# A 1-core fused network: a key floor moved from POOL to ACT, an output bias added later, and four token rows formed earlier

## The chip, the cores and the metric

The kernel runs on one core of a Trainium2 chip. The metric is the device time of one execution in microseconds. The engines are PE (TensorE: matmuls and transposes), DVE (VectorE), ACT (ScalarE), POOL (GpSimd) and SP (SyncE, which issues DMAs). Each engine works off its own list of instructions in order; semaphores order the engines among themselves.

## The reference, cut to what matters

Sixteen samples have 126 tokens each (49 from image patches, 77 from text) of width 192. All is in float32. The layers that the change touches, in their order, are:

```
h = embedding of patches and words
h = h + kernel_attention(layernorm(h)) # features exp(u - diag - stab) + 1e-4 for keys and queries
      x1 = x + attention; out = x1 + gelu_mlp(layernorm(x1)) + b2
h = h + switch_network(layernorm(h))   # 8 routes, top 1, exact gelu
h = h + causal_attention(layernorm(h)) # rotary, causal softmax
h = h + standardised_attention_and_mixture(layernorm(h))
```

The number 1e-4 that is added to each exponential is the floor of the features. `b2` is the bias of the small network's output, one number for each of the 192 columns.

## The kernel before

Every list of instructions is written out by hand, engine by engine. The 16 samples go in groups of four (G = 4, NG = 4).

**Kernel attention** (about 52 to 208 us) runs as a software pipeline of slots, one sample further in each. In a slot PE makes the key features of sample s+1, the context of sample s (keys times values, L1373, which needs the floored keys `ek` of sample s), the query features of s+1 (L1384), outputs (L1400) and transposes for the samples behind. ACT takes the exponential of the key features into `ek` (L1082), copies the context into `cb` (L1086, L1087), takes the exponential of the query features (L1090) and makes copies and norms of later samples. POOL, for each sample, adds the attended rows to `x1` (L331), adds the bias to the residual `stream` (L332), adds the two (L336), adds the floor to the 768 key features (`features_floor`, L359), and then makes the gains and squares of the sample that is four slots ahead (`kernel_tokens`, L342, L348, L353). Before some of these stand POOL's powers for whole groups (L311). DVE reduces, normalises and forms the maxima that end in `kdiag` (L598, L599), on which PE waits in every slot (L1379).

**Gelu and switch network** (208 to 408 us) run in five network slots: slot s makes the gelu network of group s and the switch network of group s-1. The sum of the gelu network waits for the semaphore `f_sum`, which POOL raises when the bias and the attention are in `stream`. The fifth slot (s = NG) has no gelu network; instead the first pieces of the causal attention stand between the parts of the last group's switch network, in the order: transposes of the group's rows (L1464), `causal_slot(-4)`, the encoder (L1499), `causal_slot(-3)`, the logits, `causal_slot(-2)`, the routes, then the four hidden chunks (L1525, L1529) and the outputs (L1540, L1541). On PE `causal_slot(-4)` is the pair of transposes (L1694) of the first causal token row, which waits for `a_xs`. On DVE the slot begins with the rotation of the first sample (L855 to L858) and goes on to the routing.

**POOL before the causal attention**: a loop over the groups g takes the power for the gelu group g (L311) and, from g = 1 on, the power for the switch group g-1 (`inverse_deviation`, L279). Only behind that loop does it form the first causal rows (`attention_tokens`, L289):

```
for g in range(NG):
    raw_power(NG + g)
    if g > 0:
        inverse_deviation(T, G, G * (g - 1))
pool.wait_ge(S("rstd_ready"), rs[0])
for s in range(-5, FILL):
    causal_slot(s)
```

The last power of the loop (g = 3) waits for the variance of the third group, which DVE makes at the end of the fourth network slot, behind that group's sums (L797).

The causal attention, the standardised attention (to about 685 us) and the mixture (to the end) follow; the change does not touch them.

Of the kernel before, what the change touches and what calls it, by code (L numbers as in the profile page):

```python
# [14 lines left out]
ALU = mybir.AluOpType  # L15
ACT = mybir.ActivationFunctionType
AX = mybir.AxisListType

B = 16
TI = 49  # L20
TT = 77
T = TI + TT
# [12 lines left out]
FILL = -1  # L35
M = 64
F = 768
# [4 lines left out]
G = 4  # L42
GT = G * T
NG = B // G
# [15 lines left out]
def program(nc, p1, tokw, tok_b, ids, types, word_emb, type_emb, rows_in, text_in, eps_in, vecs, favor_in, f_w1, f_b1, f_w2,  # L60
            enc_w, sw_w, x_w1, x_b1, x_w2, x_b2, a_w, g_w, gate_w, gate_bias, m_w1, m_b1, m_w2, m_b2, gamma,
            rope, ident_in, centre_in, same_in, causal_in, expand_in, iota_in, out):
    with ExitStack() as ctx:
        def sb(name, shape, dt=F32):
            return ctx.enter_context(nc.sbuf_tensor(name, shape, dt))
# [8 lines left out]
        stream = sb("stream", [T, B, D])  # L74
        x1w = sb("x1", [T, B, D + 1])
        x1 = x1w[:, :, 0:D]
        vec = sb("vec", [T, 9, D])
        ident = sb("ident", [128, 128])
# [16 lines left out]
        gsign = sb("gsign", [T, 1])  # L95
        gabs = sb("gabs", [T, 1])
        gneg = sb("gneg", [T, 1])
        w_f = sb("w_f", [128, 3, 2 * M])
        w_f1 = sb("w_f1", [128, NH, FP, 128])
        w_fb1 = sb("w_fb1", [128, FC])  # L100
# [56 lines left out]
        ek = fbuf[0:T, 0:2 * F].rearrange("p (u s m) -> p u s m", u=2, s=2)  # L157
# [45 lines left out]
        def S(name):  # L203
            if name not in sems:
                sems[name] = sem(name)
            return sems[name]
# [45 lines left out]
        def inside(k):  # L252

            return not isinstance(k, int) or 0 <= k < B

        @block.gpsimd
        def _(pool):
# [16 lines left out]
            rs = [0]  # L274

            def inverse_deviation(P, n, lo=0):
                rs[0] += 1
                pool.wait_ge(S("var_ready"), rs[0])
                nc.gpsimd.tensor_tensor(rstd[0:P, lo:lo + n], var[0:P, lo:lo + n], halves[0:P, 0, 0:n], ALU.pow).then_inc(S("rstd_ready"), 1)  # L279
# [47 lines left out]
            def kernel_residual(k):  # L327

                pool.wait_ge(S("f_at"), k + 1)
                pool.wait_ge(S("f_x1"), k + 1)  # L330
                nc.gpsimd.tensor_tensor(x1[:, k, :], x1[:, k, :], at[:, 0, :], ALU.add).then_inc(S("f_x1sum"), 1)  # L331
                nc.gpsimd.tensor_tensor(stream[:, k, :], stream[:, k, :], vec[:, V_FB2, :], ALU.add).then_inc(S("pool_step"), 1)  # L332
                steps[0] += 1
                pool.wait_ge(S("f_x1sum"), k + 1)
                pool.wait_ge(S("pool_step"), steps[0])
                nc.gpsimd.tensor_tensor(stream[:, k, :], stream[:, k, :], x1[:, k, :], ALU.add).then_inc(S("f_sum"), 1)  # L336

            def kernel_tokens(k):

# [12 lines left out]
                    pool.wait_ge(S("f_ss"), k - 1)  # L352
                nc.gpsimd.tensor_tensor(sq[:, k % 2, :].rearrange("p (h d) -> p h d", d=HD), padded, padded, ALU.mult).then_inc(S("f_sq"), 1)  # L353

            def features_floor(k):

                pool.wait_ge(S("f_ekexp"), k + 1)
                keys = ek[:, k % 2].rearrange("p s m -> p (s m)")
                nc.gpsimd.tensor_tensor(keys, keys, feps[0:T].to_broadcast([T, F]), ALU.add).then_inc(S("f_ek"), 1)  # L359

            def kernel_slot(s):
                if s % G == 1 and 0 < (s + 7) // G < NG:
                    raw_power((s + 7) // G)
                if s % G == 3 and 0 < (s + 5) // G < NG:
                    emb_power((s + 5) // G)
                if s % G == 2 and inside(s - 6):
                    mid_power((s - 6) // G)
                if inside(s - 1):
                    kernel_residual(s - 1)
                if s % G == 3 and 0 < (s + 5) // G < NG:  # L370
                    second_power((s + 5) // G)
                if inside(s + 1):
                    features_floor(s + 1)
                if inside(s + 4):
                    kernel_tokens(s + 4)

# [3 lines left out]
            pool.wait_ge(S("vec_in"), 16)  # L380
            for s in range(-4, B + 3):
                kernel_slot(s)
            pool.wait_ge(S("tok_mm"), NG)
            nc.gpsimd.memset(pads, 0.0).then_inc(S("pool_const"), 1)
            pool.wait_ge(S("pool_const"), 8)
# [3 lines left out]
            for g in range(NG):  # L389
                raw_power(NG + g)  # L390
                if g > 0:
                    inverse_deviation(T, G, G * (g - 1))
            pool.wait_ge(S("rstd_ready"), rs[0])
            for s in range(-5, FILL):
                causal_slot(s)
            for s in range(FILL, B + 2 + LEAD):
                if s == G - 1:
                    inverse_deviation(T, G, B - G)
# [632 lines left out]
        def _(act):  # L1031
# [45 lines left out]
            def kernel_slot(s):  # L1077
                if inside(s + 4):
                    second_norm(s + 4)
                if inside(s + 1):  # L1080
                    act.wait_ge(S("f_kmm"), s + 2)
                    nc.scalar.activation(ek[:, (s + 1) % 2], bank[0:T, 1:3, 0:6 * M], ACT.Exp).then_inc(S("f_ekexp"), 1)  # L1082
                if inside(s):
                    act.wait_ge(S("f_ctx"), s + 1)
                    ctxs = bank[:, 3, 0:6 * 2 * PAD].rearrange("p (j n) -> p j n", n=2 * PAD)
                    nc.scalar.copy(cb[0:64, :, 0:PAD], ctxs[0:64, :, 0:PAD])  # L1086
                    nc.scalar.copy(cb[64:128, :, PAD:2 * PAD], ctxs[64:128, :, PAD:2 * PAD]).then_inc(S("f_cb"), 1)  # L1087
# [124 lines left out]
            def standard_slot(s):  # L1212
# [15 lines left out]
                if inside(s + 1):  # L1228
                    take_shifted("g", s + 1)

            act.wait_ge(S("weights_in"), 16 * NW)
            for s in range(NG + 1):
                network_slot(s)
# [22 lines left out]
        def _(pe):  # L1256
# [287 lines left out]
            def network_slot(s):  # L1544
# [5 lines left out]
                    gelu_hidden(s, 1)  # L1550
                if s == NG:
                    pe.wait_ge(S("pool_const"), 11)
                    causal_slot(-4)
                if s > 0:
                    encode(s - 1)
# [370 lines left out]
```

## Time and profile before

| | |
|---|---|
| median of 3 timed runs | 1007.74 us (1004.57, 1007.74, 1010.19) |
| profiled execution | 1010.41 us, of which the span from the first to the last instruction is 1008.4 us |
| busy in the span | PE 92%, weight loads 68%, DVE 45%, ACT 33%, POOL 24% |
| mean granted TensorE clock | 0.929 of full speed |

A busy share is the union of an engine's instructions over the span. PE's share says little alone, because its instructions take about twice as long in the stretches in which the granted clock is at 0.50. The granted clock knows two levels here, 1.00 (2.4 GHz) and 0.50 (1.2 GHz); a value between them is a mean over a stretch that has both.

### The profile page before, as it was taken

The page shows a single profiled execution, that of the slowest core. Times are in us where ns is not written, and L with a number is a line of the kernel's source. Part 1 is how long each engine was busy: PE and PEld are TensorE (multiplying, and loading weights), DVE is VectorE, ACT ScalarE, POOL GpSimd, SP SyncE. Part 2 cuts the span into 40 slices and gives each one's busy share as a digit, 9 for nine tenths or more (in the row PEclk, how much of TensorE's full clock was granted, in tenths as well). Part 3 has the DMA queues.
Part 4 walks back from the last instruction along what each step waited for, and adds up shares of the span by engine and source line. Part 5 has one row for each costly group of instructions (what it writes and reads, how often), then busy time and mean ns, then how long its engine had stood idle before and what let it go on. Part 6 is the DMA issues. An engine that isn't in the chain of part 4 may idle for free.

```text
span 1008.4 us, 18091 instructions
## 1 busy us (share of the span) xinstructions
PE 927.5 (92%) x7536; PEld 684.8 (68%) x7536; DVE 454.0 (45%) x1362; ACT 333.1 (33%) x619; POOL 237.1 (24%) x243
## 2 busy tenths in 40 slices
PE   5989988979999879899998999997599999999995
PEld 5968767746566544677776777875376777767673
DVE  3675677634442421556663565563222421521313
ACT  0234444523233121255544445443121313222311
POOL 7155466620000020133423432330100000000000
PEclk9989988999999955799999999995599999999998
DMA  9560000000000000000000000000000000000000
GB/s 282 161 227 11 2 2 1 2 1 1 0 1 1 1 0 1 1 2 2 2 2 1 2 2 1 2 1 2 1 1 1 17 1 1 16 1 2 16 1 15
DMA packets 8557, 19.75 MB, mean 20 GB/s; under 512 B 3026, under 2 KB 5969, under 8 KB 8222
## 3 DMA queue, kind: packets, MB, share of 16 engines
q1 hardware_dynamic: 6258, 16.77, 5.1%
q0 software_dynamic: 1088, 1.09, 0.5%
q8 instruction: 60, 0.98, 0.4%
q10 hardware_dynamic: 1132, 0.76, 0.3%
q14 instruction: 19, 0.16, 0.1%
HBM read 17.20 MB, written 1.55 MB: 19 GB/s over the span
## 4 chain that ended last, share of the span: by engine, by line
PE 55%; issue 33%; DVE 7%; POOL 2%; ACT 1%; DMA 1%; SPq 0%; POOLq 0%; DVEq 0%; ACTq 0%
PE bank L1679 6%; PE bank L1525 4%; PE bank L1261 4%; PE bank L1443 3%; PE bank L1455 3%; PE bank L1540 3%; PE bank L1616 3%; PE bank L1604 2%; PE bank L1654 2%; PE bank L1630 2%; PE bank L1674 2%; PE bank L1340 2%; PE bank L1264 2%; PE bank L1661 1%; PE bank L1329 1%
## 5 line engine op out<-in xcount | busy, mean ns | idle before, releaser
L1491 PEld LDWEIGHTS bank<-w_m,work 128*126 128x126 f32 x768 | 124.2, 188 | 9.7 <-issue 9.7
L1491 PE MATMUL bank<-w_m,work 128*126 128x192 f32 x768 | 129.3, 328 | 0.0
L1483 PE MATMUL bank<-xt,w_m 64*128 64x504 f32 x576 | 129.1, 597 | 0.0
L1247 ACT ACTIVATE work<-bank,w_mb 128x504 f32<-128x504 f32 x96 | 60.1, 677 | 193.1 <-PE bank L1483 193.1
L1483 PEld LDWEIGHTS bank<-xt,w_m 64*128 64x128 f32 x576 | 54.9, 190 | 61.7 <-issue 61.7
L981 DVE SCALAR_TENSOR_TENSOR work<-bank,pe_,work 126x192 f32<-126x192 f32 x64 | 23.7, 413 | 152.2 <-PE bank L1491 152.0
L408 POOL TENSOR_TENSOR rstd<-var,halves 126x4 f32<-126x4 f32 x4 | 4.0, 1008 | 282.0 <-DVE var L443 282.0
L304 POOL TENSOR_TENSOR zstd<-zvar,halves 126x12 f32<-126x12 f32 x16 | 36.6, 2287 | 96.2 <-DVE zvar L927 96.2
L298 POOL TENSOR_SCALAR_AFFINE_SELECT work<-work 126x1512 f32<-126x1512 f32 x16 | 24.5, 1533 | 134.0 <-ACT work L1183 134.0
L1183 ACT ACTIVATE work<-bank 126x1512 f32<-126x1512 f32 x32 | 45.8, 1431 | 13.0 <-PE bank L1616 13.0
L1261 PE MATMUL bank<-p_sb,work 128*128 128x196 f32 x192 | 38.0, 350 | 10.2 <-DVE work L487 10.2
L1173 ACT COPY work<-bank 128x378 f32<-128x378 f32 x32 | 15.2, 475 | 92.4 <-PE bank L1630 92.4
L1679 PE MATMUL bank<-w_a,xt 96*126 96x192 f32 (+1 forms) x128 | 41.1, 447 | 2.3 <-ACT xt L1202 2.3
L1261 PEld LDWEIGHTS bank<-p_sb,work 128*128 128x128 f32 x192 | 33.1, 199 | 11.8 <-issue 10.5
L875 DVE RECIPROCAL rden<-bank 126x12 f32<-126x12 f32 x32 | 7.4, 233 | 74.5 <-PE bank L1661 74.5
L1443 PE MATMUL bank<-xt,w_f 64*128 64x504 f32 x144 | 35.2, 622 | 6.0 <-ACT work L1075 4.7
L1525 PE MATMUL bank<-seam,w_x 96*128 96x504 f32 x64 | 37.7, 719 | 2.1 <-issue 2.1
L1679 PE MATMUL bank<-w_g,seam 97*126 97x192 f32 (+1 forms) x128 | 37.4, 414 | 0.3 <-ACT work L1174 0.3
L869 DVE TENSOR_REDUCE smax<-bank 126x6 f32<-126x756 f32 x32 | 30.2, 943 | 15.2 <-PE bank L1604 15.2
L1654 PE MATMUL bank<-work,vpad 126*32 126x126 f32 x768 | 29.2, 288 | 3.8 <-DVE stream L882 2.1
L1455 PE MATMUL bank<-w_f,work 128*126 128x192 f32 x192 | 32.7, 328 | 0.0
L311 POOL TENSOR_TENSOR rawrstd<-rawvar,halves 126x4 f32<-126x4 f32 x8 | 8.8, 1098 | 100.8 <-DVE rawvar L520 100.8
(276 smaller groups left out, 1793.6 us busy)
## 6 DMA issues: line engine op xcount, KB each, us to landing
w_m<-m_w SPq DMA_DIRECT2D x2, 2304.0 KB, 20.4
work<-tokw SPq DMA_DIRECT2D x3, 960.0 KB, 8.3
p_sb<-p SPq DMA_DIRECT2D x3, 768.0 KB, 17.9
out<-stream SPq DMA_DIRECT2D x4, 378.0 KB
w_f<-f_w SPq DMA_DIRECT2D x2, 576.0 KB
vec<-vecs SPq DMA_DIRECT2D x1, 850.5 KB
p_sb<-p SPq DMA_DIRECT2D x3, 256.0 KB, 9.5
w_x<-x_w SPq DMA_DIRECT2D x2, 384.0 KB
```

The lines of the kernel that those rows point to most:

```text
L304: nc.gpsimd.tensor_tensor(zstd[:], zvar[:], halves[:, 1, 0:HEADS], ALU.pow).then_inc(S("g_std"), 1)
L1183: nc.scalar.activation(prt[:, k % 2], bank[0:T, 0:QB, 0:SB], ACT.Exp, scale=HD ** -0.5 if n == "a" else 1.0).then_inc(S(n + "_p"), 1)
L1247: nc.scalar.activation(hid[:, f, :], bank[:, 2 + 4 * (pair % 2) + f % 2, 0:GT], ACT.Relu, bias=w_mb1[:, e, f:f + 1]).then_inc(S("n_hid"), 1)
L1261: return mm(bank[:, 5 if k == 1 else 4, 0:G * TI], w[:, 0:TA], grid[:, :, dy:dy + 7, dx:dx + 7], start=first, stop=last, skip_group_check= ...
L1443: ins = mm(bank[:, 2 + h, 0:GT], w_f1[halves_of(h), c, p, :], xt3[halves_of(h), c, :], start=(c == 0), stop=(c == NH - 1))
L1455: ins = mm(bank[0:T, 4 + pair, i * D:(i + 1) * D], hid[:, f, t * T:(t + 1) * T], w_f2[:, f, :], start=(f == 0), stop=(f == FC - 1))
L1483: ins = mm(bank[:, 2 + 4 * (pair % 2) + h, 0:GT], w[rows, c, p, :], xt3[rows, c, :], start=(c == 0), stop=(c == NH - 1))
L1491: ins = mm(bank[0:T, 4 + t // 2, t % 2 * D:(t % 2 + 1) * D], hid[:, f, t * T:(t + 1) * T], w[:, f, :], start=(f == 0), stop=(f == FC - 1))
L1525: ins = mm(bank[:, hidden_bank(k, c), 0:GT], w_x1[:, h, c * 128:(c + 1) * 128], xtg[0:KC, h, :], start=(h == 0), stop=(h == NK - 1))
L1540: mm(y, xhid[:, c, t * T:(t + 1) * T], w_x2[:, c, :], start=(c == 0), stop=False)
L1654: ins = mm(bank[PAD * j:PAD * j + PAD, 6, cols], vpad[:, (k + (n == "g")) % VB, QB * c + j, :], prt[:, k % 2, j, cols], start=True, stop=True)
L1679: ins = mm(out_, tokens[0:rows, c, :], w[0:rows, c, col:col + width], start=(c == 0), stop=(c == NK - 1))
```

## The change

It has five edits. On ACT a second activation (Identity with the bias `feps` = 1e-4) follows each key exponential in place and raises `f_ek`; POOL's `features_floor` goes. On POOL the residual becomes two additions instead of three, and the 16 bias additions are made one after another behind the last kernel slot (`second_bias`). Also on POOL, the first four causal rows are formed inside the loop over the groups, at g = 2, behind the power of the second group; they wait for `n_xs`, since the buffer `xs` is the gelu network's until then. On PE `causal_slot(-4)` waits for the third group's sums (`x_sum`), since its bank holds that group's outputs until DVE has read them. On ACT a one-element Gelu into a new tile `spare` stands behind the last kernel slot.

```
-                nc.gpsimd.tensor_tensor(stream[:, k, :], stream[:, k, :], vec[:, V_FB2, :], ALU.add).then_inc(S("pool_step"), 1)
-                steps[0] += 1
                 pool.wait_ge(S("f_x1sum"), k + 1)
-                pool.wait_ge(S("pool_step"), steps[0])
-                nc.gpsimd.tensor_tensor(stream[:, k, :], stream[:, k, :], x1[:, k, :], ALU.add).then_inc(S("f_sum"), 1)
+                nc.gpsimd.tensor_tensor(stream[:, k, :], stream[:, k, :], x1[:, k, :], ALU.add).then_inc(S("f_x2sum"), 1)
+            def second_bias(k):
+                pool.wait_ge(S("f_x2sum"), k + 1)
+                nc.gpsimd.tensor_tensor(stream[:, k, :], stream[:, k, :], vec[:, V_FB2, :], ALU.add).then_inc(S("f_sum"), 1)
...
-                if inside(s + 1):
-                    features_floor(s + 1)
...
             for s in range(-4, B + 3):
                 kernel_slot(s)
+            for k in range(B):
+                second_bias(k)
...
                 if g > 0:
                     inverse_deviation(T, G, G * (g - 1))
+                if g == 2:
+                    pool.wait_ge(S("n_xs"), 2 * NG)
+                    pool.wait_ge(S("rstd_ready"), rs[0])
+                    for s in range(-5, FILL):
+                        causal_slot(s)
             pool.wait_ge(S("rstd_ready"), rs[0])
-            for s in range(-5, FILL):
-                causal_slot(s)
...
                     nc.scalar.activation(ek[:, (s + 1) % 2], bank[0:T, 1:3, 0:6 * M], ACT.Exp).then_inc(S("f_ekexp"), 1)
+                    act.wait_ge(S("f_ekexp"), s + 2)
+                    nc.scalar.activation(ek[:, (s + 1) % 2], ek[:, (s + 1) % 2], ACT.Identity, bias=feps[0:T, 0:1]).then_inc(S("f_ek"), 1)
...
+            nc.scalar.activation(spare[:], ident[0:1, 0:1], ACT.Gelu)
             act.wait_ge(S("weights_in"), 16 * NW)
...
                     pe.wait_ge(S("pool_const"), 11)
+                    pe.wait_ge(S("x_sum"), G * (NG - 1))
                     causal_slot(-4)
```

## Rows read from the trace of the kernel before

**Rows 1.** The page: granted TensorE clock in 40 equal slices of the span, in tenths.

```profile
PEclk9989988999999955799999999995599999999998
```

**Rows 2.** Windows: length, busy (instructions) of PE, PEld, DVE, ACT, POOL; clock, DMA.

```profile
52.00:208.50 156.50, 140.07 (x1404) 114.42 (x1403) 102.95 (x325) 71.05 (x146) 90.43 (x118) 0.92 0.11 39
...
348.90:408.30 59.40, 50.35 (x113) 27.41 (x112) 12.47 (x41) 9.47 (x16) 7.01 (x7) 0.54 0.00 0
```

**Rows 3.** Timeline of the fifth network slot: start, us, engine, line, [idle before <-releaser].

```profile
348.96 1.39 DVE L797 SCALAR_TENSOR_TENSOR stream<-bank,pmax,stream 126x192 f32<-126x192 f32 x4 [7.24 <-PE bank L1541]
...
352.62 1.01 POOL L279 TENSOR_TENSOR rstd<-var,halves 126x4 f32<-126x4 f32 x1 [17.27 <-DVE var L443]
...
354.90 0.63 PE L1694 MATMUL bank<-ident,xs 126*96 126x126 f32 x2 [4.98 <-POOL xs L289]
355.45 3.62 PE L1499 MATMUL bank<-seam,w_enc 96*64 96x504 f32 x4
...
364.71 0.62 DVE L855 TENSOR_TENSOR work<-bank,ropes 126x192 f32<-126x192 f32 x2 [12.17 <-PE bank L1679]
...
376.31 3.70 PE L1525 MATMUL bank<-seam,w_x 96*128 96x504 f32 x4 [2.15 <-issue]
```

**Rows 4.** The same lines at either clock: windows, then timeline.

```profile
332.00:348.85 16.85, 16.85 (x60) 9.00 (x59) 5.93 (x18) 2.73 (x4) 1.01 (x1) 1.00 0.00 1
...
376.30:408.25 31.95, 31.93 (x60) 16.71 (x60) 2.72 (x4) 2.72 (x4) 0.00 (x0) 0.50 0.00 1
...
318.05 1.91 PE L1499 MATMUL bank<-seam,w_enc 96*64 96x504 f32 x4
...
359.45 1.49 PE L1679 MATMUL bank<-w_a,xt 96*126 96x192 f32 x4
...
420.71 0.82 PE L1679 MATMUL bank<-w_a,xt 96*126 96x192 f32 x4
```

**Rows 5.** Timeline where the gelu network begins, ACT and PE.

```profile
211.41 1.28 ACT L1075 ACT_TABLE_LOAD   x1 [3.36 <-PE bank L1443]
...
214.11 4.38 PE L1443 MATMUL bank<-xt,w_f 64*128 64x504 f32 x12 [2.78 <-ACT work L1075]
...
219.92 2.81 PE L1443 MATMUL bank<-xt,w_f 64*128 64x504 f32 x12 [1.44 <-ACT work L1075]
```

**Rows 6.** Groups of POOL and ACT in the kernel attention (52 to 208.5 us).

```profile
L359 POOL TENSOR_TENSOR fbuf<-fbuf,feps 126x768 f32<-126x768 f32 x16 | 24.3, 1519 | 5.9 <-ACT fbuf L1082 5.9
...
L332 POOL TENSOR_TENSOR stream<-stream,vec 126x192 f32<-126x192 f32 x15 | 8.9, 592 | 0.0
...
L1082 ACT ACTIVATE fbuf<-bank 126x768 f32<-126x768 f32 x16 | 12.9, 804 | 14.2 <-PE bank L1340 14.2
...
L1056 ACT ACTIVATE x<-stream,embback,embrstd 126x192 f32<-126x192 f32 x16 | 8.8, 550 | 0.0
```

**Rows 7.** Timeline and window of one kernel slot, DVE and PE late.

```profile
153.50 0.35 DVE L582 TENSOR_REDUCE ssum<-sq 126x12 f32<-126x192 f32 x1 [1.26 <-POOL sq L353]
...
156.35 0.60 PE L1379 MATMUL bank<-kdiag,ones 12*126 12x12 f32 x2 [2.63 <-DVE kdiag L599]
...
155.90:162.70 6.80, 6.35 (x42) 5.12 (x44) 4.61 (x9) 3.73 (x9) 3.51 (x5) 0.50 0.00 0
```

**Rows 8.** Timeline: POOL's floor and DVE's sum of variances, together and alone.

```profile
195.10 1.47 POOL L359 TENSOR_TENSOR fbuf<-fbuf,feps 126x768 f32<-126x768 f32 x1
195.16 1.43 DVE L516 TENSOR_TENSOR midvar<-midst 126x4 f32<-126x4 f32 x1
...
145.60 0.15 DVE L516 TENSOR_TENSOR embvar<-embst 126x4 f32<-126x4 f32 x1
```

**Rows 9.** Timeline: ACT and PE in a steady slot, and a slot with norms first.

```profile
180.44 0.31 ACT L1086 COPY cb<-bank 64x192 f32<-64x192 f32 x1 [0.67 <-PE bank L1373]
...
181.69 0.80 ACT L1090 ACTIVATE fbuf<-bank 128x756 f32<-128x756 f32 x1 [0.62 <-PE bank L1384]
...
137.08 0.94 PE L1384 MATMUL bank<-xsh,w_f 64*128 64x126 f32 x12 [1.41 <-ACT fbuf L1082]
```

More of the change, by code:

```diff
@@ L97, in program @@
         gneg = sb("gneg", [T, 1])
+        spare = sb("spare", [1, 1])
         w_f = sb("w_f", [128, 3, 2 * M])
@@ L353, in kernel_tokens @@
                 nc.gpsimd.tensor_tensor(sq[:, k % 2, :].rearrange("p (h d) -> p h d", d=HD), padded, padded, ALU.mult).then_inc(S("f_sq"), 1)
[L355 to L359, printed above, removed]
             def kernel_slot(s):
```

## The prediction

> **What bounds the kernel now.** I read the granted clock over the span first. It is full nearly everywhere; the two slices at 5 tenths that begin near 353 us, and the one at 7 behind them, are the deepest hole before the tail of the standardised attention [rows 1]. The windows by stage put it in the fifth network slot: 59.4 us at a mean clock of 0.54, with PE busy for 50.35 of them [rows 2]. So this stage is bound by PE running at its lower level, 1.2 GHz. The timeline shows how it begins: PE goes idle at 349.9, because the first causal row comes from POOL, POOL's rows stand behind its power at 352.62, and that power waits for the third group's variance. The transposes start at 354.90 after 4.98 us idle [rows 3]. From there on every PE line takes about twice its time. The same sixty matmuls of the hidden chunks and outputs take 16.85 us in the fourth slot and 31.95 us here, with hardly a gap in PE, and still the clock rises only within the slice that begins at 403 us [rows 4, 1]. That is what the reader should carry along: once the clock is down, this stage's own work does not bring it up again.
>
> The kernel attention (52 to 208 us) is bound by PE too, at a mean clock of 0.92; POOL is busy for 90.43 of 156.5 us, ACT for 71.05 [rows 2]. ACT has room there; where it is late, it is late in single slots.
>
> **The change part by part.** *First rows ahead of the third group.* POOL makes four rows behind the second group's power, whose variance is older by one network slot. POOL stands idle for 17.27 us in front of the power at 352.62 [rows 3]; four rows of 192 columns, each surely under the 1.52 us of its 768-column addition [rows 6], take at most 6.1 us, so they lie in idle time. Without that cover they would push the third group's power back by as much. What PE waits for next is its own new wait: the third group's sums, whose last ends at 348.96 + 1.39 = 350.35 [rows 3]. Behind that wait on PE stand the encoder and all that follows, but nothing that could have run earlier, since the transposes stood there already. The start moves from 354.90 to about 350.4: 4.5 us.
>
> Then the clock. Between the transposes and the first rotation (354.90 to 364.71, [rows 3]) PE has the encoder, one value projection and one query-key projection. At the full clock the encoder takes 1.91 instead of 3.62 us and the value projection 0.82 instead of 1.49 [rows 3, 4]; the query-key projection has twice the columns, so about 1.3 us less. Together 3.7 us, if the clock holds so far. I take that it does, because the idle time left in that piece is short: two hand-overs to ACT.
>
> Behind it the rotation on DVE, the routing and the second rotation leave PE idle, at the full clock more than now: the wait in front of the first hidden chunk alone is 2.15 us at the low clock [rows 3], and DVE's and ACT's own times there do not shrink. In this trace waits of that size came with a fall: 2.63 us in front of 156.35, with the window 155.90 to 162.70 wholly at 0.50 [rows 7], and 2.78 us in front of 214.11 [rows 5], where the twelve matmuls take 4.38 instead of 2.81 us. So I take that the clock falls between the first and the second rotation and stays down for the hidden chunks and outputs, which then repeat the times of before. The Trainium skill's page "TensorE: Matmul & The Clock Gate", section "Why this matters for your kernels", speaks against that: throughput drops come from long idle gaps between bursts of matmuls. By that rule this change takes out the one long gap and the clock would hold, which is the first rival below. The trace agrees as to the 4.98 us, but also shows falls behind waits half as long. Term: 4.5 + 3.7 = 8.2 us. Bounds: 4.5 (it falls at once) and 28.5, worked out at the first rival.
>
> *The one-element Gelu.* ACT is idle for 3.36 us in front of the table load at 211.41, and the load's 1.28 us stand between PE's first hidden pair and the Gelu that frees the bank [rows 5]. Moved into the idle time, PE's wait of 2.78 becomes 1.5 us, which is close to the 1.44 in front of 219.92, behind which the clock was full. So the second pair takes 2.81 instead of 4.38. Term: 1.28 + 1.57 = 2.85; bounds 1.28 and 2.85. Nothing queues behind the new instruction that was ready earlier.
>
> *The bias behind the kernel attention.* Sixteen additions of 0.59 us [rows 6], about 10 us, now run from about 213 to 223 us on POOL. The first reader, the first sums of the gelu network, needs two samples' additions, which come first, and PE's outputs, which follow the third hidden pair's end at 219.92 + 2.81 = 222.7 [rows 5]. Hidden; without that cover each addition would cost its 0.59.
>
> *The floor on ACT.* POOL loses 1.52 us (L359) and 0.59 us (L332) in every slot [rows 6], so a sample's tokens come up to 2.1 us earlier. Where does POOL end a wait? In the slot at 153.50, DVE waits 1.26 us for POOL's squares, so `kdiag` is late and PE idles 2.63 us in front of 156.35, with 6.8 us at 0.50 behind it, of which PE is busy 6.35 [rows 7]. The 1.26 go; if the clock then held, half of the 6.35 would go too (3.2), and I count half of that, 1.6. Term 2.9, bounds 0 and 4.4. POOL's floor also holds DVE: the sum of variances at 195.16 ends with the floor beside it, at 1.43 instead of 0.15 us [rows 8]. Three groups have such moments inside the stage; PE waits directly behind one of them. I count 1.3 once; bounds 0 and 3.9.
>
> Against that stand 16 activations on ACT. The trace has no Identity of 768 columns. From below: the exponential of the same size without a bias operand, 0.80 us. From above: 192 columns with two operands take 0.55; 576 more at 0.80/768 each give 1.15 [rows 6]. I take 1.05, its wait on the exponential included, nearer to the upper end because of the operand and that wait. Behind it queue the copies into `cb` and the query exponential. In a steady slot ACT idles 0.67 us in front of the first and 0.62 in front of the other [rows 9]: 1.29 us hold 1.05, so nothing. Where norms come first and PE already waits for ACT (1.41 us in front of 137.08, [rows 9]), the copies are late and the next transposes with them; I take 0.4 in each of four such slots. Term -1.6, bounds 0 and 16 x 1.05 = -16.8. Kernel attention together: 2.9 + 1.3 - 1.6 = +2.6.
>
> Sum: 8.2 + 2.85 + 2.6 = 13.7 us. Against the profiled execution's 1010.4 that gives 996.7; the median of the three runs lies 2.7 below that execution, so I forecast 994.
>
> **The rivals.** *The clock holds through the whole fifth slot.* Then, besides the 8.2, the work between the rotations loses some 2.7 us, the hidden chunks and outputs 31.95 - 16.85 = 15.1 [rows 4], and the first pieces of the causal attention some 2.5, since a slice with a mean of 7 tenths [rows 1] has 10 to 15 us at half clock, of which 5 lie before 408.25. That is 28.5 in all; with 2.85 and 2.6 the median would be 974 us. For it: the fourth slot runs the same matmuls at 1.00, and the one 4.98 us wait is gone. Against it: the waits of 2.63 and 2.78 us and their falls [rows 5, 7]. The page above would have it so. Chance 0.08.
>
> *The clock falls at once, and the kernel attention gives nothing.* The start still moves by 4.5, the table load gives 1.28, the activations take 1.6: 4.2 us, 1003.5. For it: PE is short of work from the transposes of the routed rows on. Against: 2.6 and 2.78 us waits stood before the falls, here 0.5. The same time comes out if POOL's rows are somehow not there at 350. Chance 0.11.
>
> *ACT becomes the bound of the kernel attention.* If the whole 1.05 us stood on the path in every slot, 16.8 would stand against 8.2 + 2.85: 5.7 us slower, a median of 1013.5. It decides from 0.7 us a slot on. For it: cb and the query exponential queue behind the floor, and PE waits for both. Against: 1.29 us idle in the steady slot [rows 9]. Chance 0.03.
>
> **How the numbers follow.** The forecast has 0.78: the term of 8.2, the gelu term at either bound and a kernel attention between +8.3 (both gains at their bounds, the loss at 0) and -3 (no gain, twice my loss) reach from 988 to 1001, and the spread of the three runs (5.6 us) widens that to 985 and 1002. The rivals have 0.08 (974), 0.11 (1003.5) and 0.03 (1013.5). About 0.5%, some 5 us, is what a measurement of this kernel can tell from no change: faster means below 1002.7, slower above 1012.8. Faster: 0.78 + 0.08 + a third of the second rival, 0.9; same 0.07; slower 0.03. The range from 979 to 1003 leaves out the first rival, the third and half of the second.
>
> **What would show it.** In the profile after: PE's wait in front of the first transposes of the fifth slot about 0.5 us and named by DVE's sums; no POOL wait there; granted clock full up to about that piece's end and 0.50 in the hidden chunks, which take near 32 us (17 if the first rival holds). A table load inside ACT's idle time before the first Gelu, and the second hidden pair near 2.8 us. In the kernel attention one activation of 0.8 to 1.15 us behind each key exponential, POOL about 34 us less busy, and the slot time of a steady slot unchanged. The prediction is wrong if the hidden chunks run at the full clock, if steady kernel slots grow, or if new falls of the clock appear where there were none.

## The result and the profile after

The changed kernel takes 978.65 us in the median of four executions (976.21 to 981.02); the kernel before took 1006.62 beside it (1004.57 to 1010.19). The ratio is 0.972, with a 95% interval from 0.968 to 0.976. The forecast was 994 with a range from 979 to 1003, so the change gave about 28 us where 13.7 were forecast, and the time lies 0.35 us below the range. The profiled execution took 977.34 us with a span of 975.6, against 1010.41 and 1008.4 before. A ratio leaves out executions more than 1.5% above the fastest of the same kernel, which can remove the upper executions of the kernel before, so below, medians, profiles and the mean clock carry the argument.

The granted clock in 40 slices of the changed kernel, which answers to [rows 1], has one slice at 5 tenths and one at 7 in the fifth network slot, where the kernel before has two at 5 and one at 7:

```profile
PEclk9999989999999957999999999997799999999998
```

The timeline of the fifth network slot, which answers to [rows 3] (start, us, engine, line, idle before and its releaser):

```profile
336.94 1.39 DVE L796 SCALAR_TENSOR_TENSOR stream<-bank,pmax,stream 126x192 f32<-126x192 f32 x4 [7.24 <-PE bank L1543]
...
338.43 0.39 PE L1697 MATMUL bank<-ident,xs 126*96 126x126 f32 x2 [0.54 <-issue]
...
338.98 1.91 PE L1501 MATMUL bank<-seam,w_enc 96*64 96x504 f32 x4 [0.16 <-ACT seam L1124]
...
340.60 1.01 POOL L280 TENSOR_TENSOR rstd<-var,halves 126x4 f32<-126x4 f32 x1 [17.24 <-DVE var L442]
...
344.29 0.62 DVE L854 TENSOR_TENSOR work<-bank,ropes 126x192 f32<-126x192 f32 x2 [3.77 <-PE bank L1682]
...
346.02 1.52 PE L1633 MATMUL bank<-ident,p_sb 126*128 126x126 f32 x6 [1.06 <-DVE p_sb L857]
...
350.01 2.89 PE L1682 MATMUL bank<-w_a,xt 96*126 96x384 f32 x4 [0.77 <-ACT xt L1203]
...
355.89 3.70 PE L1527 MATMUL bank<-seam,w_x 96*128 96x504 f32 x4 [2.15 <-issue]
...
372.61 2.93 PE L1542 MATMUL bank<-w_x,fbuf 128*126 128x192 f32 x8
...
376.13 1.57 PE L1542 MATMUL bank<-w_x,fbuf 128*126 128x192 f32 x8
```

The causal transposes are now L1697. PE is idle for 0.54 us in front of them instead of 4.98, and they start 0.10 us behind the end of DVE's sums (336.94 + 1.39). POOL's power at 340.60 now stands behind the rows and holds up nobody. The encoder takes 1.91 us instead of 3.62: the clock is still full there. It falls in the wait of 1.06 us for the first rotation (the transposes L1633 behind it take 1.52 us), and the first hidden chunk takes 3.70 us as before. But four chunks and one block of outputs later, at 376.13, the block takes 1.57 us instead of 2.93: the clock is back.

The windows of the changed kernel say the same (length, busy time and instructions of PE, PEld, DVE, ACT and POOL, then clock, DMA share, GB/s):

```profile
51.00:199.30 148.30, 134.73 (x1404) 110.00 (x1402) 94.66 (x325) 85.13 (x163) 57.30 (x87) 0.97 0.12 41
338.40:355.80 17.40, 12.56 (x44) 7.51 (x44) 8.30 (x32) 6.20 (x12) 3.00 (x3) 0.69 0.00 0
355.85:375.75 19.90, 19.86 (x29) 7.80 (x30) 2.71 (x4) 2.72 (x4) 0.00 (x0) 0.50 0.00 1
375.75:382.25 6.50, 6.49 (x32) 4.83 (x31) 0.00 (x0) 0.00 (x0) 0.00 (x0) 1.00 0.00 0
...
345.15:375.80 30.65, 26.87 (x49) 12.24 (x50) 8.18 (x23) 5.67 (x10) 0.00 (x0) 0.50 0.00 1
...
669.40:696.70 27.30, 15.20 (x83) 9.84 (x83) 7.45 (x23) 2.74 (x6) 2.90 (x1) 0.50 0.00 1
```

Hidden chunks and outputs take 26.4 us (355.85 to 382.25) against 31.95 in [rows 4]. The whole low stretch here is 30.65 us. In the kernel before, the stretches at these two places were 61.4 and 44.4 us:

```profile
353.80:415.20 61.40, 54.72 (x142) 31.11 (x143) 14.26 (x42) 9.29 (x17) 5.93 (x6) 0.50 0.00 0
684.90:729.30 44.40, 28.90 (x200) 19.62 (x202) 12.67 (x38) 7.76 (x13) 4.76 (x2) 0.50 0.00 1
```

Where the 32.8 us between the two spans come from, read by the starts and ends of the same instructions: 1.1 us ahead of the first features; 8.1 in the kernel attention (first features to the gelu network's first matmul, 155.59 to 147.51); 2.85 at the first Gelu; 8.4 from the start of the fifth slot to its first hidden chunk (4.45 of wait, 3.95 behind it); 5.6 in its hidden chunks and outputs; 2.6 in the first slots of the causal attention, which the old low stretch still covered; -1.3 in the standardised attention (a new fall of 3.4 us at 515.8); 5.8 at its end and the start of the mixture, where the low stretch was 17 us shorter; -0.2 to the end.

### The profile page after: what moved, and what is told of

Its sections match the earlier page's. It is cut to its first block, busy times and chain, and to the rows that moved or that the text cites. A ratio compares the mean times of both kernels' runs of the same rounds, so it can differ in the third digit from the quotient of the medians.

```text
span 975.6 us, 18078 instructions
## 1 busy us (share of the span) xinstructions
PE 902.7 (93%) x7536; PEld 668.0 (68%) x7536; DVE 446.3 (46%) x1362; ACT 346.8 (36%) x636; POOL 214.2 (22%) x227
## 4 chain that ended last, share of the span: by engine, by line
PE 55%; issue 33%; DVE 7%; ACT 3%; POOL 1%; POOLq 0%; DVEq 0%; ACTq 0%
PE bank L1682 6%; PE bank L1527 4%; PE bank L1263 4%; PE bank L1445 3%; PE bank L1457 3%; PE bank L1619 3%; PE bank L1542 3%; PE bank L1607 2%; PE bank L1657 2%; PE bank L1342 2%; PE bank L1633 2%; PE bank L1677 2%; PE bank L1664 1%; PE bank L1266 1%; PE bank L1331 1%
## 5 line engine op out<-in xcount | busy, mean ns | idle before, releaser
L1682 PE MATMUL bank<-w_a,xt 96*126 96x192 f32 (+1 forms) x128 | 38.7, 426 | 2.3 <-ACT xt L1203 2.3
L1457 PEld LDWEIGHTS bank<-w_f,work 128*126 128x126 f32 x192 | 31.0, 188 | 0.8 <-issue 0.7
## 6 DMA issues: line engine op xcount, KB each, us to landing
p_sb<-p SPq DMA_DIRECT2D x3, 768.0 KB, 17.2
```

Source lines behind the costliest of these rows:

```text
L1457: ins = mm(bank[0:T, 4 + pair, i * D:(i + 1) * D], hid[:, f, t * T:(t + 1) * T], w_f2[:, f, :], start=(f == 0), stop=(f == FC - 1))
L1682: ins = mm(out_, tokens[0:rows, c, :], w[0:rows, c, col:col + width], start=(c == 0), stop=(c == NK - 1))
```

## The experiments

From here on the *low time* of an execution is twice (1 - mean granted clock) times its span; that holds because the clock has two levels, the lower being half of the upper. For the two profiled executions it gives 143 and 80 us.

Beside these experiments the kernel before ran 54 times, at 991.5 to 1010.7 us, with mean clocks from 0.929 to 0.951. Its executions bunch: 13 lie between 991.5 and 996.6 us, the other 41 from 1001 us up.

| kernel | median us (range, executions) | mean low time us | causal transposes to last output us (profile) |
|---|---|---|---|
| before | 1005.18 (991.5 to 1010.7, 54) | 128 | 53.3 and 53.3 |
| changed | 978.65 and 980.54 (969.9 to 985.2, 10) | 83 | 43.8 and 41.1 |
| rows ahead alone | 985.57 (981.2 to 996.3, 4) | 95 | 44.0 |
| floor alone | 1000.63 (995.4 to 1003.4, 10) | 120 | 53.3 |
| bias alone | 993.99 (990.1 to 1006.2, 10) | 112 | 46.4 |
| one-element Gelu alone | 1002.27 (990.5 to 1003.9, 10) | 120 | 53.3 |
| changed, without rows ahead | 995.16 (988.8 to 999.8, 12) | 113 | 53.3 |
| changed, floor left on POOL | 981.61 (977.4 to 987.4, 6) | 88 | 39.5 |

**One part at a time.** Four kernels make one part of the change each.

Rows ahead alone:

```
+                if g == 2:
+                    pool.wait_ge(S("n_xs"), 2 * NG)
+                    pool.wait_ge(S("rstd_ready"), rs[0])
+                    for s in range(-5, FILL):
+                        causal_slot(s)
...
+                    pe.wait_ge(S("x_sum"), G * (NG - 1))
                     causal_slot(-4)
```

> Only the four rows ahead of the third group, and PE's wait for that group's sums. Theory 1 (the term of the prediction, plus a clock that rises earlier because the slot starts earlier): the first hidden chunk comes 8 us earlier and the causal attention 14 to 17 us earlier, time 990 to 994. Theory 2 (the earlier rise of the clock inside the outputs was chance of that execution): 8 us in all, time near 998. Kernel attention unchanged under both.

Measured: 985.57 us, ratio 0.986 (0.970 to 1.003). The transposes start 10.43 us earlier than in the kernel before and the network 5.99 earlier (1.25 of it ahead of the first features; most of the rest is the kernel attention, whose code is that of before, with 13.65 us of low clock in it instead of 23.9), so the wait gave 4.44 us. To the first hidden chunk 8.4 are gained, to the last output 13.75. The low stretch was 30.7 us. So this part gives its 8.4 us and, besides, 5.4 inside the dense matmuls. Theory 1 holds for the first hidden chunk and for the causal attention, which is 16.3 us earlier by the network's time; the whole time is 4 us below its range, and the kernel attention, expected unchanged, was 4.9 us shorter.

Floor alone:

```
-                if inside(s + 1):
-                    features_floor(s + 1)
...
+                    act.wait_ge(S("f_ekexp"), s + 2)
+                    nc.scalar.activation(ek[:, (s + 1) % 2], ek[:, (s + 1) % 2], ACT.Identity, bias=feps[0:T, 0:1]).then_inc(S("f_ek"), 1)
```

> Only the key floor on ACT instead of POOL. Theory 1 (POOL's floor is what made the kernel attention late): the gelu network starts 6 to 9 us earlier. Theory 2 (the bias additions in POOL's queue are as much to blame): 2 to 4 us. Theory 3 (the falls of the clock in that stage lie where they lie by chance): 0 to 3 us, with falls at other places.

Measured: 1000.63 us, ratio 1.000 (0.995 to 1.005). The gelu network starts 6.6 us earlier than in the first profile of before, as theory 1 said, but the low clock explains most of it: the kernel attention took 150.2 us with 13.65 of low clock in it. Two executions of the old code there with as much low clock took 150.7 and 151.2 (rows ahead alone, and the covered wait below). So the floor is worth 0.5 to 1.0 us, which is theory 3.

Bias alone:

```
-                nc.gpsimd.tensor_tensor(stream[:, k, :], stream[:, k, :], vec[:, V_FB2, :], ALU.add).then_inc(S("pool_step"), 1)
...
+            for k in range(B):
+                second_bias(k)
```

> Only the 16 bias additions moved behind the kernel attention. Theory 1: under 2 us earlier at the gelu network. Theory 2 (the bias additions in POOL's queue are as much to blame): 3 to 5 us.

Measured: 993.99 us, ratio 1.000 (0.995 to 1.006). The kernel attention took 151.2 us with 17.1 of low clock, against 151.9 with 16.4 in the second profile of the kernel before; the direct gain is near 1 us, as theory 1 said. The fifth slot has the code of before, with the wait of 4.98 us in it, and yet its profiled execution had two shorter low stretches there, 20.5 and 17.1 us instead of 61.4, and its last output came 7.0 us earlier by the network's time:

```profile
347.90:368.30 20.40, 17.41 (x44) 9.92 (x44) 4.35 (x18) 5.75 (x11) 5.94 (x6) 0.50 0.00 0
371.80:388.80 17.00, 17.00 (x27) 6.46 (x25) 2.72 (x4) 2.72 (x4) 0.00 (x0) 0.50 0.01 1
```

So the length of that stretch is not fixed by the code of the slot alone. The executions spread from 990 to 1006 us.

One-element Gelu alone:

```
+            nc.scalar.activation(spare[:], ident[0:1, 0:1], ACT.Gelu)
             act.wait_ge(S("weights_in"), 16 * NW)
```

> Only the one-element Gelu behind the last kernel slot. Theory 1: 2.85 us less between the first and the third hidden pair (1.28 of table load, 1.57 of half clock), time 2 to 3 us less. Rival: the clock falls all the same, 1.3 us.

Measured: 1002.27 us, ratio 1.001 (0.995 to 1.007). In the profile the kernel attention is that of before to 0.2 us, and the network then runs 2.85 us earlier: the forecast's term to the digit, and too small for this comparison of whole times.

**Two parts taken out, and the changed kernel again.** The changed kernel itself:

> The changed kernel itself, unaltered, for more executions of it beside the kernels of this call. Theory A (the clock's low stretches set the time: each low microsecond costs about 0.42 us, what is left is near 945 us, and the change shortens the low stretches for good): 975 to 985 us in nearly every execution, mean clock 0.954 to 0.960. Theory B (short low stretches were a lucky draw of the four executions so far): a spread as wide as that of the kernel before, near 20 us, with some executions at 990 us and over.

Measured: 980.54 us (969.87 to 985.22), ratio 0.975 (0.967 to 0.983). The ten executions of the changed kernel spread by 15 us, so the second theory was right about a spread, though none reached 990 us; but their mean clocks are 0.952 to 0.971, all above the 0.951 that no execution of the kernel before passed. The shift is real, the single value drawn. Its second profile has the waits of the first one in the fifth slot, and the clock fell at another place in it:

```profile
346.39 0.86 PE L1633 MATMUL bank<-ident,p_sb 126*128 126x126 f32 x6 [1.06 <-DVE p_sb L857]
...
353.40 1.93 PE L1527 MATMUL bank<-seam,w_x 96*128 96x504 f32 x4 [2.56 <-issue]
...
355.25:375.70 20.45, 20.45 (x37) 9.74 (x36) 2.72 (x4) 2.72 (x4) 0.00 (x0) 0.50 0.00 1
```

The transposes behind the wait of 1.06 us take 0.86 us instead of 1.52, and the first hidden chunk 1.93 instead of 3.70: here the clock held through both rotations and fell 1.8 us into the hidden chunks.

The change without the rows ahead (only the floor, bias and Gelu edits shown above):

> The change without the rows formed ahead: floor on ACT, bias behind the kernel attention, one-element Gelu. Theory A (direct terms add, the low clock is what differs): causal transposes of the fifth slot start with the wait of before (near 5 us, ended by POOL), the low stretch behind them is 40 to 61 us in the usual execution, and the time is 988 to 1002 us. Rival (the three other edits together make the low stretches short): 978 to 986 us, no worse than the changed kernel by more than the 4.5 us of the wait.

Measured: 995.16 us, ratio 0.993 (0.989 to 0.997). The wait of 5 us and the low stretch (54.6 us) are back, and the causal transposes to the last output take 53.3 us, as in the kernel before:

```profile
343.67 0.63 PE L1693 MATMUL bank<-ident,xs 126*96 126x126 f32 x2 [4.98 <-POOL xs L290]
```

Against the changed kernel it loses 14.6 to 16.5 us.

The change with the floor on POOL (all edits but that of the floor):

> The change with the floor left on POOL. Theory A (rows ahead and the one-element Gelu hold nearly all of the gain): 977 to 986 us, gelu start within 3 us of the full change once the low time of the kernel attention is allowed for. Rival (the floor's move to ACT is the larger part of the excess over the forecast, by the 9.2 us that the kernel attention came out shorter): 985 to 992 us.

Measured: 981.61 us, ratio 0.980 (0.974 to 0.986): within 3 us of the changed kernel. The gelu network starts 7.5 us later than in the changed kernel, but with 24.0 us of low clock in the kernel attention against 10.2. The floor's move is not where the excess comes from.

**Waits covered.** If TensorE's short waits bring the low clock, then idle-time matmuls in those waits should take it away without making anything ready earlier. They write a PSUM bank that nobody reads and change no result. The first test puts five into the wait of the *kernel before* and moves nothing:

```
+            def keep_busy(n):
+                for i in range(n):
+                    mm(bank[:, 3, 0:GT], w_x1[:, 0, 0:128], w_x1[:, 0, 0:GT], start=True, stop=True)
...
                 if s == NG:
+                    keep_busy(5)
                     pe.wait_ge(S("pool_const"), 11)
                     causal_slot(-4)
```

> The kernel before with five idle-time matmuls of near 0.9 us ahead of the causal transposes of the fifth network slot, into a bank that nothing reads; POOL's rows come when they came before. Theory A (TensorE's wait of 5 us is what starts the long low stretch): the causal transposes start no earlier by the network's time, but the clock falls later or not at all, the low stretch in hidden chunks and outputs is at most 31 us against 38 to 61 us in the runs without rows ahead, and the time is 983 to 995 us with no execution above 1000. Rival (the length of that stretch is set by the order of the work, or by chance): 38 to 61 us low, median at 1000 to 1006 us.

Measured: 992.88 us (991.52 to 995.93), ratio 0.989 (0.985 to 0.993). The timeline and two windows of this kernel:

```profile
344.49 4.39 PE L1546 MATMUL bank<-w_x 96*128 96x504 f32 x10
...
349.64 0.39 PE L1699 MATMUL bank<-ident,xs 126*96 126x126 f32 x2 [0.76 <-POOL xs L289]
...
364.01 1.99 PE L1525 MATMUL bank<-seam,w_x 96*128 96x504 f32 x4 [2.56 <-issue]
...
365.80:386.20 20.40, 20.40 (x37) 9.74 (x36) 2.72 (x4) 2.73 (x4) 0.00 (x0) 0.50 0.00 0
393.10:403.30 10.20, 9.44 (x51) 6.69 (x51) 4.36 (x14) 1.91 (x5) 0.00 (x0) 0.50 0.01 2
```

The transposes come when they came before (5.26 us earlier, as the network is), released by POOL as before, and PE is now busy in front of them (L1546 is the filler). Yet from there to the last output it takes 40.9 us instead of 53.3. The low stretches are 20.4 us, from inside the first hidden chunks on, and 10.2 behind the last output, instead of 61.4. So most of what the rows ahead gave (13.75 us to the last output) is to be had without moving a row (12.5; in the causal attention, behind the second stretch, 10.5 of 16.3): it is the clock that the wait of 5 us costs. One profile alone doesn't prove that, since the bias alone came 7.0 us earlier there with the wait in place. The executions bear it out: all six lie below 996 us, with 91 to 101 us of low time, against 11 of 54 of the kernel before, with 97 to 143.

The second test covers the other waits of that slot too, still in the kernel before:

```
                     logits(s - 1)
                 if s == NG:
+                    keep_busy(1)
...
                     routes(s - 1)
+                if s == NG:
+                    keep_busy(3)
```

> The kernel before with the same five matmuls and one more behind the logits, three more behind the routes: every wait of TensorE in the fifth slot covered, no row formed earlier. Theory A: the clock stays at 1.00 through hidden chunks and outputs, or falls for under 7 us, outputs end 20 to 26 us earlier by the network's time than in the kernel before, time 976 to 988 us. Rival: the low stretch stays over 30 us and the time is over 995 us.

Measured: 987.23 us (977.24 to 992.89), ratio 0.979 (0.972 to 0.985). Transposes to last output: 31.5 us. Window of the hidden chunks and outputs:

```profile
363.10:380.40 17.30, 17.22 (x61) 9.27 (x60) 2.74 (x5) 2.72 (x4) 0.00 (x0) 1.00 0.00 0
```

That is close to the 16.85 of the fourth slot [rows 4]: with every wait covered the clock held from the transposes to the last output in this execution. Two of the six executions took over 992 us, above the range of theory A.

The same one and three fillers in the changed kernel, with its wait already gone:

> The changed kernel with idle-time matmuls in the fifth network slot (one between the logits and the first rotation, three behind the routes, into a PSUM bank that nothing reads; they add no result). Theory A: the fall of the clock between the first and the second rotation comes from TensorE's waits there, so it does not fall, the causal hidden chunks run in 1.9 us instead of 3.7, hidden chunks and outputs take near 17 us instead of 26, and the time is 964 to 971 us. Rival (the fall does not depend on those waits): the clock falls all the same, the fillers cost their own 0.5 us each on the path, and the time is 978 to 982 us.

Measured: 975.62 us (966.13 to 979.86), ratio 0.972 (0.965 to 0.979). Window and first hidden chunk:

```profile
359.60:376.90 17.30, 17.21 (x61) 9.27 (x60) 2.75 (x5) 2.73 (x4) 0.00 (x0) 1.00 0.00 1
...
359.67 1.93 PE L1527 MATMUL bank<-seam,w_x 96*128 96x504 f32 x4
```

The hidden chunks and outputs came out as expected, 33.1 us from the transposes to the last output instead of 43.8, though the clock fell all the same in the first rotation, for 3.4 us (from 350.1). The time came out 4.9 us under that of the changed kernel beside it, not the 10 to 16 expected: the profiled execution had 20.5 us of low clock in the kernel attention against 10.2, and that stage was 4 us longer.

Last, the changed kernel with fillers in the other waits too: kernel attention, the end of the standardised attention, and the wait ahead of the mixture.

```
+                if s in (5, 7):
+                    pe.wait_ge(S("tok_in"), 2 * G)
+                    for i in range(2):
+                        mm(bank[:, 4, 0:6 * M], ident[:], w_f[:].rearrange("p w m -> p (w m)"), start=True, stop=True)
...
+            def fill_last(n, width):
+                for i in range(n):
+                    mm(bank[:, 4, 0:width], w_g[0:KC, 0, 0:128], w_g[0:KC, 0, 0:width], start=True, stop=True)
...
+                    fill_last(last, GT // 2)
                     attended_transposes("g", s - 1)
...
+            fill_last(9, GT)
             doubled_tokens(0, range(G))
```

> The changed kernel with idle-time matmuls at four places: two ahead of the column sums of slots 5 and 7 of the kernel attention, one and three in the fifth network slot, one of half the columns ahead of each late wait in the last four slots of the standardised attention, nine in the wait of 9.2 us ahead of the mixture. They add nothing to a result. Theory A (low stretches set the excess): low time in all under 35 us against 78 to 94, the start of the mixture runs at full clock, and the time is 955 to 968 us. Rival (fillers lengthen the path by what they take, or the clock falls all the same): 972 to 982 us.

Measured: 964.2 us (959.88 to 969.15), ratio 0.959 (0.954 to 0.964). It beats both kernels: its slowest execution lies below the fastest of the changed kernel (969.87). Its low stretches outside the last microseconds were five, the longest 13.6 us:

```profile
63.10:69.90 6.80, 6.40 (x44) 5.04 (x46) 3.56 (x12) 2.12 (x4) 4.53 (x5) 0.50 1.04 369
134.80:138.20 3.40, 3.40 (x24) 2.24 (x20) 1.05 (x4) 1.85 (x5) 1.28 (x2) 0.50 0.00 0
373.70:377.10 3.40, 3.40 (x35) 3.17 (x28) 2.65 (x9) 0.85 (x2) 0.00 (x0) 0.50 0.00 0
646.80:660.40 13.60, 13.16 (x94) 9.83 (x98) 4.36 (x12) 2.75 (x4) 1.85 (x1) 0.50 0.01 2
680.90:687.70 6.80, 6.29 (x34) 4.29 (x36) 0.52 (x3) 0.45 (x2) 0.00 (x0) 0.50 0.00 0
```

Mean low time over its six executions is 32 us. The expected low time held on average and not in the profiled execution (46 us), which took 968.86 us. The start of the mixture, expected at full clock, had the last of these five stretches.

**The kernel before once more**, for a second profile:

> The kernel before itself, for a second profile of it. Theory A: work outside the low stretches takes the same time to 0.2 us in each stage as in the first profile, and its time differs from it by 0.4 us for each microsecond of low clock, so 991 to 1010 us. Rival: the stages differ by waits, not by the clock.

Measured: 1007.14 us. Its low stretches in the fifth slot and at the mixture are those of the first profile, 61.4 and 44.4 us, and from the third hidden pair of the gelu network on every stage starts 3.3 us earlier, to 0.1 us alike. The first features start 1.7 us earlier, 2.1 us are lost in the first two hidden pairs, where 4.1 us more were low, and most is gained in the kernel attention, 151.9 instead of 155.6 us, where 16.4 us were low instead of 23.9 and the waits in front of three column sums were 0.66, 2.05 and 1.21 us instead of 1.95 and 2.63 in front of two. So the waits differ as well in that stage, though the code is the same.

## Why the prediction went as it did

**The first rows ahead: start and front piece right.** Forecast 4.5 us for the start and 3.7 for the piece behind it; measured 4.45 and 3.95, in the changed kernel and alone. POOL's four rows took 3.99 us in the third network slot, and the 16 bias additions 10.95 us with 4.54 us of idle time behind them, so both stood in idle time, as forecast.

**The step that failed** is "the clock falls between the first and the second rotation and stays down for the hidden chunks and outputs, which then repeat the times of before". In the first profile it fell a little ahead of that, while DVE still turned the first row; in the second it held through both rotations and fell 1.8 us into the hidden chunks. In neither did it stay down: it rose inside the outputs, after 30.65 and 20.45 us. In the first profile the chunks and outputs took 26.4 us instead of near 32, and the first causal slots 2.6 less. That made the term 16.6 us instead of 8.2. The reason given was drawn from [rows 4]: there the same sixty matmuls did not bring the clock up in 31.95 us, and I read this as a property of that work. With the wait covered, and with nothing else moved, the clock rose after 20.4 us of the same work. So the wait cost twice: its own 4.5 us, and more low clock behind it (the mean low time went from 128 to 96 us with it covered).

The Trainium skill's page "TensorE: Matmul & The Clock Gate", section "Why this matters for your kernels", warns of long idle gaps between bursts. For the gap of 5 us the runs agree: covering it took 30.8 us of low clock away. But in the first profile of the changed kernel the clock fell with no wait above 1.06 us from the transposes on. The same page of the Trainium skill, section "A second HAM failure mode: psum-queue depth-cycling", tells of a kernel whose clock swings with frequent short idling of TensorE. That is nearer to what this slot shows, since only with its short waits covered did the clock hold through the hidden chunks and outputs.

**The first profile's other low stretches were taken as fixed.** This is the other half of the excess. The sum was made against an execution with 143 us of low time, and the forecast let all of it outside its own terms stand. In the kernel attention 8.1 us were gained where 2.6 were forecast, but the low time there was 10.2 instead of 23.9 us. The kernel before with the covered slot (an execution with the old kernel attention) also had 10.2. The two, from first features to the first hidden matmul, the changed kernel first and the old code second:

```profile
51.84 0.93 PE L1342 MATMUL bank<-w_f,xht 64*126 64x128 f32 x12
...
199.35 2.81 PE L1445 MATMUL bank<-xt,w_f 64*128 64x504 f32 x12
```

```profile
52.31 0.93 PE L1340 MATMUL bank<-w_f,xht 64*126 64x128 f32 x12
...
202.58 2.81 PE L1443 MATMUL bank<-xt,w_f 64*128 64x504 f32 x12
```

147.51 against 150.27: 2.8 us at equal low time, and 2.1 and 2.3 in two further executions with both edits and 10.2 us low. The forecast's 2.6 lies in that range by luck of its parts: 1.6 of it was clock, which this comparison leaves out, so what was forecast for it is 1.0. The other 5.3 us of the 8.1 go with fewer falls, and old code has them too. At the start of the mixture 5.8 us came from a low stretch of 27.3 instead of 44.4 us, though nothing was changed there. Other profiles without fillers there show 27 to 38 us at that place, with and without the rows ahead, and the second profile of the kernel before 44, so no edit can be named for it.

**The sum over executions.** Within each kernel, time follows low time with a slope of 0.40 us for each microsecond (fitted over all executions, each kernel about its own mean). The changed kernel's mean is 979.6 us with 83 us low, the mean before 1003.3 with 128. Of the 24 us between them, 45 x 0.40 = 18 are clock and 6 are not. The forecast's terms, split in the same way, were 6.9 of clock (3.7 in the front piece, 1.57 behind the table load, 1.6 in the late slot) and 6.8 of the rest. So the part that is not clock came out near its forecast in sum, and the clock's part was short by 11 us. The page of the Trainium skill named above, section "Terms", prices low time at half of it; the 0.40 measured here is less. Some of the low time lies in TensorE's waits: in the low stretch of 44.4 us PE was busy for 28.9.

**The kernel attention's parts.** The added activation is L1083; groups of the changed kernel between 51 and 199.3 us:

```profile
L1083 ACT ACTIVATE fbuf<-fbuf,feps 126x768 f32<-126x768 f32 x16 | 15.0, 935 | 0.5
L1081 ACT ACTIVATE fbuf<-bank 126x768 f32<-126x768 f32 x16 | 12.9, 803 | 11.9 <-PE bank L1342 11.9
```

It takes 0.94 us, between the bounds 0.80 and 1.15. A steady slot keeps its 6.80 us, and the late slot of [rows 7] is hardly late any more; the column sums of the changed kernel:

```profile
150.51 0.38 PE L1381 MATMUL bank<-kdiag,ones 12*126 12x12 f32 x2 [0.57 <-DVE kdiag L598]
158.42 0.38 PE L1381 MATMUL bank<-kdiag,ones 12*126 12x12 f32 x2
165.22 0.38 PE L1381 MATMUL bank<-kdiag,ones 12*126 12x12 f32 x2
172.02 0.38 PE L1381 MATMUL bank<-kdiag,ones 12*126 12x12 f32 x2
```

PE waits 0.57 us at 150.51 where it waited 2.63. But profiles with the old code of this stage show 0.25 to 2.63 us there, and the floor alone 1.19, so this cannot be credited to the change, and the term of 2.9 us for one late slot is not shown. Between the second profile of the changed kernel and the kernel before with the covered slot, which have three low stretches of 3.4 us each in this stage, the gain lies in five slots with 0.2 to 0.6 us each. POOL is busy for 57.30 us instead of 90.43. How the gain divides between the two edits was not forecast: the floor alone gives 0.5 to 1.0 us, and the kernel without the floor's move, 154.3 us at 24.0 us low against 155.6 at 23.9 before, gives the bias 1.3 (near 1 us alone). So the bias is worth about as much as the floor, for the POOL time that it frees.

**The Gelu** gave 2.85 of 2.85 in the changed kernel and alone. With the floor left on POOL the clock was low there all the same, and it gave 1.24, the lower bound; so 1.57 of the term hangs on the clock. The table load stands at 198.90, in ACT's idle time, and the second pair of the changed kernel answers to [rows 5]:

```profile
198.90 1.28 ACT L1232 ACT_TABLE_LOAD   x1
...
203.66 2.81 PE L1445 MATMUL bank<-xt,w_f 64*128 64x504 f32 x12 [1.50 <-ACT work L1074]
```

**The rivals.** The clock did not hold through the slot; it does so only with fillers, where hidden chunks and outputs take 17.2 us against the 16.85 that the first rival assumed. It did not fall at once either, and ACT did not become a bound: the copies into `cb` follow the new activation with no gap in ACT, and the steady slot did not grow.

**What stays open.** Why the low stretch ended after 30.65 us in the changed kernel and after 61.4 in the kernel before, with dense matmuls at the end of both, is shown as far as the wait ahead of the piece. It isn't the whole: the bias alone ran the fifth slot of before, its wait of 4.98 us included, with 37.6 us low. Why the clock fell in one profile of the changed kernel at the wait of 1.06 us, and in the other not until 10 us later, is open too. The executions of the kernel before below 997 us had 97 to 115 us of low time in all; none of them was profiled, so where they were faster isn't known.

## What to carry to other kernels

In a kernel bound by TensorE, a wait of a few microseconds ahead of a dense stage can be worth more than its length: price it by the low stretch behind it in the trace (5 us of wait went with 31 us more of low clock here, some 12 us of time). Before making a sum against one profile, ask which of its low stretches would come again: look at the spread of the timed runs and at the mean clock of each. Where a wait can't be removed, a few matmuls into an unread bank can take its place; here, at four places, they took the changed kernel from 980.5 to 964.2 us.

## What the runs showed of the hardware

- The clock stayed at its lower level through gapless work: in the kernel before, PE was busy for 31.93 of 31.95 us [rows 4] and the clock did not rise. In the changed kernel it rose after 19.9 us of the same work.
- Identical code draws different low stretches from one execution to the next: the kernel before ran with 97 to 143 us of low time, and from 991.5 to 1010.7 us; at 0.40 us for each microsecond of low time, some 18 of these 19 us are the clock, by this estimate.
- A stretch at the low clock can follow waits that are each about 1 us: in the first profile of the changed kernel it began inside a wait of 1.06 us, and the waits between the transposes and that one were 0.16 and 0.76 us. In the second profile, with the same waits, the clock held there.
